# Splitting twelve weight pieces straight from SBUF, without a TensorE copy, in steps 23 to 30 of a gated attention and expert kernel

## The edit

Twelve pieces, instead of eight, are split in steps 23 to 30: one and two in turn. For these TensorE makes no copy: VectorE waits for the high half and reads it from the weight buffer in SBUF, where ScalarE wrote it. The eight pieces of steps 31 to 34 are then pieces 12 to 19, and four instead of eight are left for the time after the steps: two in the middle of the list work, two behind it. These twelve still go through PSUM. The wait of `scores` for `lo` goes, as does `split_before`, which it used. The rule of the loads keeps its form, so that only the loads of the last four wait for a scatter.

```diff
-            ALONE = NT - 2 - SHARE_AT
-            SPLIT_OF = {SHARE_AT + 1 + i: range(i, i + 1) for i in range(ALONE)}
+            ALONE = (NT - 2 - SHARE_AT) * 3 // 2
+            SPLIT_OF = {SHARE_AT + 1 + i: range((3 * i + 1) // 2, (3 * i + 4) // 2) for i in range(NT - 2 - SHARE_AT)}
             SPLIT_OF.update({NT - 1 + i: range(ALONE + 2 * i, ALONE + 2 * i + 2) for i in range(4)})
             SPLIT_LAST = range(ALONE + 8, 3 * NWP)
...
-            def split_before(k):
-                return sum(len(SPLIT_OF[i]) for i in SPLIT_OF if i < k)
...
                         wait(pe, sc_done, j)
-                        wait(pe, lo_done, 2 * split_before(j - 1))
                         wait(pe, pT_done, 2 * (j - 1))
...
                         for c in range(2):
-                            wait(pe, lo_done, 2 * i - 1 + c)
+                            pe.wait_ge(lo_done, 2 * i - 1 + c)
                             nc.tensor.matmul(split_keep(i, c), identh[0:rows, 0:rows], half_of(i, dst, c),
                                              start=True, stop=True).then_inc(hi_done, 1)
...
                         for i in split_pieces(k):
-                            pe.wait_ge(sc_done, min(k + 2, NT))
-                            keep(i)
+                            if i >= ALONE:
+                                pe.wait_ge(sc_done, NT)
+                                keep(i)
...
                         for c in range(2):
-                            dve.wait_ge(hi_done, 2 * i + c + 1)
+                            if i < ALONE:
+                                dve.wait_ge(hi_made, i + 1)
+                                h = half_of(i, split_dst(i, 0), c)
+                            else:
+                                dve.wait_ge(hi_done, 2 * (i - ALONE) + c + 1)
+                                h = split_keep(i, c)
                             nc.vector.scalar_tensor_tensor(half_of(i, l, c), half_of(i, src, c),
-                                                           inv2[0:rows, i // NWP:i // NWP + 1], split_keep(i, c),
+                                                           inv2[0:rows, i // NWP:i // NWP + 1], h,
                                                            ALU.mult, ALU.subtract).then_inc(lo_done, 1)
```

## The computation

```python
def _L0_ffn_ref(hidden_states, gate_w, w_gate, w_up, w_down):
    ...
    g = jnp.einsum('ech,ehi->eci', xg, w_gate)
    u = jnp.einsum('ech,ehi->eci', xg, w_up)
    y = jnp.einsum('eci,eih->ech', jax.nn.silu(g) * u, w_down).reshape(E * C, H)
    out = jnp.zeros((T + 1, H), x.dtype).at[t_slot].add(w_slot[:, None] * y)
    return out[:T].reshape(B, S, H)
x = x + jnp.tanh(g_xattn[0]) * _L0_xattn_ref(_layernorm(x, axis=-1), ctx_2048, ctx_2048)
x = x + jnp.tanh(g_ffn[0]) * _L0_ffn_ref(_layernorm(x, axis=-1), L0_ffn_gate_w, L0_ffn_w_gate, L0_ffn_w_up, L0_ffn_w_down)
```

## Where the time went without the edit

| | before |
|---|---|
| time, median of 3 runs | 875.65 us (874.5 to 879.54) |
| profiled execution | 878.03 us, span 875.5 us |
| TensorE, VectorE, ScalarE, GpSimd busy in the span | 80%, 79%, 66%, 62% |
| 285 to 305 us (steps of the first stage): the same four | 14.20, 13.15, 15.80, 11.60 us of 20; granted clock 0.50 |
| 405 to 425 us (expert stage): the same four | 19.31, 15.99, 14.11, 9.42 us of 20; granted clock 1.00 |
| part of a gate or up piece, `hi` and `lo` (median) | 604 and 608 ns |
| part of a down piece, `hi` and `lo` (median) | 706 and 738 ns |
| first matmul of the expert stage | 399.81 us |

### One profiled run, no edit

How to read it: one execution, slowest core, us unless ns; L and a number is a source line. 1 busy time by engine, 2 the same in 40 slices (tenths; PEclk the granted TensorE clock), 3 DMA queues, 4 the chain that set the end, 5 groups by cost and what they waited for, 6 DMA issues and landing times.

```text
span 875.5 us, 27120 instructions
## 1 busy us (share of the span) xinstructions
PE 698.7 (80%) x7439; PEld 552.6 (63%) x7439; DVE 695.8 (79%) x2174; ACT 581.9 (66%) x1504; POOL 540.5 (62%) x597
## 2 busy tenths in 40 slices
PE   3877776766666765467999999999999999968766
PEld 2665665555555554215877877778888787747544
DVE  8779989999766666674888888888888888857866
ACT  5799887987888887444777777777777777750000
POOL 4166777777776567751777777677777777770000
PEclk9995556555566555557999999999999999988999
DMA  8657777777445445665777777777777777798997
GB/s 233 191 187 254 247 242 244 257 257 246 161 165 173 153 140 165 194 199 145 220 221 224 218 222 223 217 220 219 228 226 228 227 219 224 222 363 325 423 419 318
DMA packets 138605, 202.62 MB, mean 231 GB/s; under 512 B 50656, under 2 KB 114144, under 8 KB 135136
## 3 DMA queue, kind: packets, MB, share of 16 engines
q1 hardware_dynamic: 107312, 118.61, 45.6%
q0 software_dynamic: 26112, 77.63, 23.7%
q10 hardware_dynamic: 5040, 4.66, 1.6%
HBM read 114.07 MB, written 86.77 MB: 229 GB/s over the span
## 4 chain that ended last, share of the span: by engine, by line
PE 42%; DMA 6%; DVE 4%; issue 2%; ACT 0%; DVEq 0%; SPq 0%
PE gu_ps L1186 20%; PE y_ps L1207 10%; PE xT_ps L1175 7%; DMA yl<-ytab 6%; PE hT_ps L1197 4%; PE y_ps L1233 1%; DVE yv L1346 1%; DVE xs L1353 1%; DVE ysum L1351 1%; DVE ysum L1348 1%; DVE yb L1326 0%; DMA xt<-xg 0%; ACT hb L1255 0%; DVE hf L1311 0%; DVE xT L1293 0%
## 5 line engine op out<-in xcount | busy, mean ns | idle before, releaser
L1364 POOL DMA_INDIRECT ytab<-yb,ids x288 | 279.5, 970 | 112.6 <-issue 82.8
L1070 POOL DMA_INDIRECT xg<-xrow,slots x256 | 247.5, 967 | 96.5 <-issue 74.0
L1186 PE MATMUL gu_ps<-wgu,xT 128*128 x1728 | 192.2, 248 | 8.7 <-issue 2.0
L1186 PEld LDWEIGHTS gu_ps<-wgu,xT 128*128 128x128 f16 x1728 | 128.8, 97 | 68.8 <-issue 46.5
L599 ACT ACTIVATE pr<-sc,nmax 128x64 f32<-128x64 f32 x512 | 125.4, 338 | 0.6 <-DVE nmax L745 0.6
L1207 PE MATMUL y_ps<-wdn,hT 96*128 x864 | 118.3, 272 | 0.1
L1255 ACT ACTIVATE hb<-hf,wfac 128x192 f16<-128x192 f32 x144 | 65.5, 455 | 69.6 <-DVE hf L1311 69.6
L1311 DVE SCALAR_TENSOR_TENSOR hf<-gu_ps,xt,sg 128x96 f32<-128x96 f32 x288 | 83.0, 313 | 21.0 <-issue 20.5
L1326 DVE COPY yb<-y_ps 128x512 f32<-128x512 f32 x144 | 98.3, 683 | 0.9 <-PE y_ps L1207 0.9
L1175 PE MATMUL xT_ps<-identh,xt 128*128 128x128 f16 x1152 | 88.7, 220 | 5.3 <-DMA xt<-xg 5.3
L1242 ACT ACTIVATE xT<-xT_ps 128x512 f16<-128x512 f16 x144 | 85.9, 596 | 10.4 <-PE xT_ps L1175 7.2
(11 more groups left out here) (192 smaller groups left out, 1101.7 us busy)
## 6 DMA issues: line engine op xcount, KB each, us to landing
xt<-xg SPq DMA_DIRECT2D x285, 152.0 KB
yl<-ytab SPq DMA_DIRECT2D x26, 1024.0 KB, 13.2
cdup<-in_ctx_dram SPq DMA_DIRECT2D x64, 128.0 KB, 3.9
stage<-in_L_ffn_w_gate_dram SPq DMA_DIRECT2D x16, 384.0 KB
stage<-in_L_ffn_w_up_dram SPq DMA_DIRECT2D x16, 384.0 KB
stage<-in_L_ffn_w_down_dram SPq DMA_DIRECT2D x16, 384.0 KB
xg<-zrow SPq DMA_DIRECT2D x32, 152.0 KB
ytab<-yb,ids POOLq DMA_INDIRECT x288
```

The lines of the kernel that those rows point to most:

```text
L1070: nc.gpsimd.indirect_dma_start(xg, bass.IndirectOffsetOnAxis(ap=slots[b][:, j % 2, c:c + 1], axis=0), xrow[:, j % XR, :], None).then_inc(s ...
L1186: last = nc.tensor.matmul(gu_ps[b][:, t * GU:(t + 1) * GU], xT[b][:, t, src + half, :], wgu[:, part, half, bass.ds(at, GU)], start=(i == 0 ...
L1364: nc.gpsimd.indirect_dma_start(ytab_all, bass.IndirectOffsetOnAxis(ap=ids[q % RI][:, t:t + 1], axis=0), yb[r][:, t, :], None).then_inc(yb_ ...
```

## Measured

Change in run time: -1.3%.

| | before | after |
|---|---|---|
| time, median of 4 runs each | 877.47 us | 865.73 us (863.74 to 866.59) |
| ratio of the times, 95% interval | | 0.9866 [0.9843, 0.9888] |
| span of the profiled execution | 875.5 us | 864.7 us |
| ScalarE, VectorE, GpSimd busy, 285 to 305 us, of 20 us | 15.80, 13.15, 11.60 | 18.44, 15.79, 13.78 |

What follows compares the result with a forecast made beforehand. Bound by a ScalarE, TensorE and VectorE loop in the attention steps, then by a weight-splitting tail. Steps 8.6 us plus tail 4.5 us made 13 us, cut to 12 us: 863.5 us, range 858 to 870.

Steps and rivals of the forecast that it cites:

- the steps: Attention steps 23 to 30: without copies, eight idle times of 1.6 us go, less 4.4 us for extra pieces; 8.6 us gained.
- the tail: Weight splitting before the expert stage: 6.2 us off VectorE, less 1 us for longer pieces and GpSimd's lag; 4.5 us gained.
- the expert stage: The stage after the weight splitting: no gain expected, since TensorE already ran there at full clock.
- GpSimd permits the gain: In the attention steps: 16 scatters for two steps take 20.2 us, and GpSimd idled 12.1 us in 100 us.
- what the copy waited for: End of an attention step: TensorE's copy waits for ScalarE's split, next transposes queue behind it, ScalarE idles 1.6 us each.
- the term of 13 us: ScalarE's idle time before the transposed scores, 1.6 us in each of eight steps that lose the copy.
- GpSimd's last scatter: End of the weight splitting: issued by 387.14 us, must still land, about 1 to 2 us behind VectorE's shortened path.
- the late load: Pieces 20 and 21, loaded only after a later scatter lands, may arrive late and queue the list work on VectorE.
- the way to the other side: Late pieces 20 and 21, fuller ScalarE and VectorE, slower clock at the expert stage's start: 880 us; slower given 0.03.
- small waits: Whole kernel: with extra VectorE work they eat some of the 13 us sum, so 12 us was forecast.

## Looking back

### Why the prediction came out right, and where it was wrong

**The outcome.** The kernel became 11.7 us faster (ratio 0.9866, interval 0.9843 to 0.9888), and the forecast was 12 us. The cause is that TensorE no longer copies the high halves in steps 23 to 30: with that alone, and the pieces left where they were, the kernel was faster by the ratio 0.9846, and with the pieces moved but still copied it did not change (0.9995). In what follows the eight steps run from the exponentials of step 23 to those of step 31, the tail from there to the first matmul of the expert stage.

**Right: the steps.** The forecast read that TensorE's copy waits for ScalarE's last work of a step, that the next step's transposes queue behind it, and that ScalarE then idles for them 1.6 us a step; 13 us in eight steps, less 4.4 us for four more pieces on ScalarE, 8.6 us in all. The changed kernel's eight steps took 8.3 us less (85.69 against 93.96 us). Both terms held singly. Without the copies and with no extra pieces the eight steps were 12.6 us shorter, and the four extra pieces then cost 4.3 us (85.69 against 81.35 us). The forecast also asked whether GpSimd permits the gain: its 16 scatters of two steps take 20.2 us, and without the copies two steps came down to 20.3 us on average. That GpSimd held them there is not shown, as ScalarE too was busy 19.30 of 20.59 us in two of these steps.

**Half right: what the copy waited for.** The forecast took one step as the pattern of all. In the four steps of its kind the copy waited for ScalarE's split and ScalarE idled 1.8 us. In the other four, those with ScalarE's normalizing for the routing behind the split, the copy's last wait was for VectorE's masked scores, which came 0.4 us after the split in the step looked at, and ScalarE idled 1.1 to 1.9 us. The idle times of the eight steps sum to 12.4 us, so the term of 13 us held all the same.

**What in the copy costs.** Not its work alone: copies of older halves, which wait for VectorE's masked scores but not for the halves of their own step, left the time at that of the changed kernel (ratio 0.9850) and its steps 1.9 us longer. A wait for the high halves in TensorE's order, with no copy, took back 6.9 us of the eight steps. Wait and copy together, with the wait for the PSUM buffer that VectorE must first have read and that for the scores, take 13.9 us (99.62 against 85.69 us). How the other 7.0 us divide between the copy's own time behind the wait and the two further waits, no run shows. With the wait alone TensorE stood 29.1 us in eight steps ahead of its transposes, and in the step looked at they started 0.10 us after ScalarE's split had ended. The Trainium skill, in PSUM — Partial Sum Buffer, section Engine vs sequencer instructions, has it that matmuls start and complete in program order; by that rule no transpose behind the wait can pass it, and this trace agrees (301.03 us, after a split that ended at 300.93 us).

**Wrong in size: the tail.** The forecast took 6.2 us for four pieces fewer behind the list work, less 1 us for longer pieces ahead of it and a little for GpSimd's last scatter, and put 4.5 us. The tail became only 1.7 us shorter (59.91 against 61.58 us). The step that failed is that the loads of the pieces in the middle of the list work were taken to arrive in time. Each of the last loads waits until a certain tile has been scattered, and the tile is chosen by the piece's number; with the last pieces 20 to 23 instead of 16 to 23, the first of them waits for tile 29 and not for tile 28. Its load waited 13.1 us for that scatter, and VectorE idled 3.97 us with the list work behind it. In the kernel with the pieces moved but still copied, whose eight steps were 13.9 us longer than the changed kernel's, the wait for tile 29 cost nothing (idle time 0.87 us), and the tail was 5.1 us shorter than before. With this load made to wait for tile 28 the idle time was 0.87 us, the tail 57.26 us, 4.3 us shorter than before, and the kernel took 862.94 us against 865.50 us for the changed kernel measured beside it. GpSimd's last scatter was then the next limit, as the forecast had it: behind it the queue of the loads waited for the other engines 0.2 us, and 2.9 us in the changed kernel. The forecast had named the late load as part of the way to the other side, and gave it no share in the sum.

**Not foreseen, not explained, and luck in the total.** Nothing was expected from the expert stage and what follows it. In the profile this rest was 0.9 us shorter (474.8 against 475.7 us). Over the eight profiles it lies between 473.8 and 476.1 us, with no order that follows the changes, so this is spread as far as these runs show. The steps and the tail together gave 9.9 us, where the forecast had 13.1 us for them and took off 1 us for small waits. The 11.7 us of the medians come so near to 12 us by that deduction, by the 0.9 us, and by spread from run to run; this nearness is luck.

**The extra pieces.** With the copies gone, moving the four pieces was worth nothing: 4.3 us more in the steps against 1.9 us less in the tail, and the kernel without the move took 863.94 us, against 865.73 us with it. These two were timed on different occasions, and their intervals to before meet (0.9825 to 0.9868 and 0.9843 to 0.9888), so that the time alone does not settle it. With the earlier load the move about balances: against the kernel without the move the steps are 4.6 us longer and the tail 4.5 us shorter, and the time was 862.94 us. Moves of fewer or more pieces were not tried.

### What to carry to other kernels

When an engine's small side task waits for the last work of another engine's step, look at what is queued behind it: price the task by the idle time that comes back to the bounding engine, not by its own length. Not all of it has to come back: 5.1 us of such idle time, left in place in one run, made the steps only 1.9 us longer. Then read more than one step, as the same task can wait for another engine in the next. Moving work out of a tail into a loop gains nothing where the loop's fullest engine has to take it: here four pieces made the steps 4.3 us longer and gave back 1.9 us behind them, and even with the earlier load no more than the 4.6 us that they had cost. When pieces are renumbered or moved, follow every wait that is computed from their numbers, loads above all, and ask what each transfer then waits for.

### What the runs showed of the hardware that was not expected

VectorE's subtraction of 384 elements per partition took the same whether the second operand came from PSUM in float32 (median 608 ns) or from SBUF in float16 (610 ns), with the first from SBUF in both. The Trainium skill, in VectorE: DVE Perf Modes, section The TRN2 errata, has a fixed cost of 120 cycles for PSUM and 58 for SBUF sources at 0.96 GHz. If it went by the second operand, an estimate from these two figures would make the SBUF form 65 ns shorter. These two forms, which differ in the type of that operand too, do not show it; the measurement decides.
